# Routing a mixture of experts from the unnormalised residual, with the branch behind the flag and the weights inside the first expert

## The chip, the core and the metric

One core of a Trainium2 chip runs the whole kernel. TensorE (PE) multiplies matrices, VectorE (DVE) and ScalarE (ACT) work elementwise, GpSimd (POOL) does small helper work, and the DMA queue of SyncE (SP) brings weights. The metric is device time in microseconds (us), from one launch; the output must match the reference in fp32.

## The reference

A perceiver layer on 256 tokens of 512 channels (x) and 25088 context rows. Three residual blocks follow one another; the change lies in the third.

```python
x = x + xattn(ctx, ctx, layernorm(x), wi, Wo, bo)      # 25088 keys, 16 tiled heads
x = x + attn(layernorm(x), qK, ..., fK, fV)            # pattention, causal heads, pattention f
x = x + ffn(layernorm(x), w12, w3, gate_w)             # 8 experts, top 2

def ffn(x, w12, w3, gate_w):                           # x: 256 x 512, E = 8, H = 1024
    scores = einsum('btd,ed->bte', x, gate_w)
    topk_scores, topk_idx = top_k(scores, 2)
    topk_probs = softmax(topk_scores)
    h1, h2 = split(einsum('btd,ehd->bteh', x, w12))    # 2 x 1024 hidden
    expert_out = einsum('bteh,edh->bted', silu(h1) * h2, w3)
    return sum_e(weight[e] * expert_out[e])            # weights are 0 but for the two chosen
```

## The kernel before

Each engine has its own program, written in order by hand; they meet at semaphores. `ev(name)` is a semaphore by name, and `then(ins)` on DVE lets the next DVE instruction start only when this one has ended. Tokens lie in two tiles of 128 (`st` = 0, 1; `ST` = 2), channels in four chunks of 128 (`k`; `KC` = 4).

**From the feed-forward to the router.** `f_out` on PE ends the third pattention; DVE adds it to the residual `xres` (L1749), takes mean and variance (L1436, L1437), ACT the root (L1106), DVE writes the normalised `hln` (L1442). PE turns `hln` (L571), ACT copies it out as `hT` (L1114), PE multiplies with the gate (L888). All of it is done tile by tile, and the logits are ready when the second tile is through.

**The router** is a run of DVE operations on tiles of 128 x 16 (two token tiles by eight experts), each under `then`. For n = 0 and 1 it finds the largest logit, its lowest index and a one-hot row (L1795 to L1800), and their sum is `chosen` (L1804). PE counts (L898 to L902) how many tokens before each one chose the same expert, and how many in all. Meanwhile DVE and ACT make the two weights (L1805 to L1812 and the exp L1352). Then DVE sets `flag` (L1818), which says whether an expert has more than 128 tokens, makes `place` (L1820), and one-hot rows `sel` of experts 0 and 1 (L1825, `select`).

**The branch.** Every engine loads `flag` and branches. These inputs take the sparse side. There PE gathers the tokens of two experts at a time (`gather`, L947, from `row_hi` and `row_lo`, the two fp32r parts of `hln`), ACT and DVE copy them out as `xg` (L1367, L1856), and PE starts on the expert.

**An expert** has twelve weight parts. For each, ACT rounds a raw half unit to fp32r (`high`, L1199) and DVE takes the rest (`low`, L1604); parts 0 to 7 meet `xg` in 48 matmuls (L987), parts 8 to 11 meet the hidden rows in 24 (L1020). Four ring places hold parts, so part i waits until PE has used part i-4. Between the two groups ACT takes silu (L1373), DVE gates (L1862), PE turns the hidden rows (L996), ACT and DVE copy them out in two parts (L1377, L1867). For a pair of experts PE also turns `sel` and gathers the next pair; a finished expert's rows are scattered back (L968, L969). SP reloads a weight place once its `low` is done.

`row_lo` is made on POOL (L479). `first_high` and the first `low_part` calls prepare parts 0 to 3 of expert 0 ahead of the branch.

## Time and profile before

| | us |
|---|---|
| median of 3 runs (563.63 to 563.7) | 563.63 |
| the profiled execution's own time | 565.72 |
| its span, first to last instruction | 563.9 |
| PE busy (share of the span) | 505.0 (90%) |
| DVE busy | 425.0 (75%) |
| ACT busy | 328.4 (58%) |
| POOL busy | 36.3 (6%) |
| mean granted TensorE clock | 0.962 |

Times in the rows count from the first instruction of the span. The profiled execution is 1.8 us longer than its span, since starting and ending lie around it, and 2.1 us longer than the median. "L1604" is a line of the kernel before. A clock of 1.00 is 2.4 GHz and one of 0.50 is 1.2 GHz. Busy shares say little here: the kernel goes through stages with different limits, and the router is one in which PE has nearly nothing to do.

### The profile page before, as it was taken

How to read it: one execution, taken by the hardware profiler on the slowest of the kernel's cores; microseconds unless marked ns; L12 is line 12 of the kernel's file. 1: busy time of each engine (PE TensorE's matmuls, PEld its weight loads, DVE VectorE, ACT ScalarE, POOL GpSimd, SP SyncE). 2: the span in 40 equal slices, each digit the busy share in tenths (PEclk: the TensorE clock that was granted, in tenths of full speed). 3: DMA queues.
4: the chain of work that ended last, by engine and by line, in shares of the span. 5: the costliest groups of instructions: out<-in, count | busy, mean ns of one | idle time of the engine just before them, and what ended most of it. 6: DMA issues, size and time to landing. Idle time of an engine off the chain costs nothing.

```text
span 563.9 us, 11010 instructions
## 1 busy us (share of the span) xinstructions
PE 505.0 (90%) x4155; PEld 339.4 (60%) x4155; DVE 425.0 (75%) x704; ACT 328.4 (58%) x638; POOL 36.3 (6%) x109
## 2 busy tenths in 40 slices
PE   5989999999999697489988789894899999999995
PEld 1434544445444254178856568674778888888873
DVE  2377777877778876858664766998888998998994
ACT  2444554455544254645655536983687787888772
POOL 3000000000002300000312000001000000000000
PEclk9999999999999797989999889996899999999999
DMA  8899888888888200416420210378677987986001
GB/s 336 309 350 388 335 324 326 326 325 324 320 346 300 76 1 2 149 76 224 150 74 2 79 71 9 141 298 303 226 285 305 359 305 275 391 312 221 1 1 41
DMA packets 35937, 122.45 MB, mean 217 GB/s; under 512 B 2609, under 2 KB 2609, under 8 KB 31282
## 3 DMA queue, kind: packets, MB, share of 16 engines
q1 hardware_dynamic: 35602, 121.27, 57.7%
q8 instruction: 34, 0.56, 0.4%
q10 hardware_dynamic: 288, 0.52, 0.3%
q14 instruction: 13, 0.11, 0.1%
HBM read 121.26 MB, written 0.52 MB: 216 GB/s over the span
## 4 chain that ended last, share of the span: by engine, by line
PE 46%; DVE 9%; ACT 5%; issue 1%; DVEq 0%; POOL 0%; ACTq 0%
PE score_banks L987 15%; PE bank L1020 8%; PE score_banks L657 2%; PE score_banks L844 2%; PE score_banks L704 2%; PE score_banks L947 2%; PE score_banks L868 2%; DVE w_split L1744 1%; PE bank L667 1%; PE bank L844 1%; PE bank L996 1%; PE bank L537 1%; PE bank L657 1%; ACT arena L1303 1%; PE score_banks L667 1%
## 5 line engine op out<-in xcount | busy, mean ns | idle before, releaser
L1068 ACT ACTIVATE xprobs<-score_banks,small 128x512 f32<-128x512 f32 (+1 forms) x104 | 67.9, 664 | 104.3 <-DVEq L1479 69.3
L1604 DVE TENSOR_TENSOR w_split<-arena,w_split 128x1024 fp32r<-128x1024 f32 x96 | 114.2, 1221 | 6.7 <-ACT w_split L1199 4.5
L1199 ACT ACTIVATE w_split<-arena 128x1024 fp32r<-128x1024 f32 x96 | 100.7, 1060 | 14.8 <-PE score_banks L987 10.5
L491 PE MATMUL bank<-arena,wi_sb 128*64 128x512 f32 (+1 forms) x400 | 93.3, 608 | 6.4 <-DMA arena<-in_ctxT 6.4
L987 PE MATMUL score_banks<-w_split,xg 128*128 128x512 f32 x384 | 88.6, 390 | 1.4 <-ACT xg L1367 1.4
L1488 DVE STREAM_TRANSPOSE xprobsT<-xprobs 128x1024 f32<-128x1024 f32 (+1 forms) x52 | 61.6, 1184 | 34.8 <-ACT xprobs L1068 33.5
L987 PEld LDWEIGHTS score_banks<-w_split,xg 128*128 128x128 f32 x384 | 71.8, 188 | 17.0 <-ACT xg L1367 1.7
L1460 DVE TENSOR_REDUCE small<-score_banks 128x2 f32<-128x1024 f32 (+1 forms) x52 | 57.4, 1139 | 16.2 <-PE score_banks L522 16.1
L491 PEld LDWEIGHTS bank<-arena,wi_sb 128*64 128x64 f32 x400 | 27.0, 140 | 56.1 <-issue 54.8
L522 PE MATMUL score_banks<-k_full,hT 64*32 64x256 f32 (+1 forms) x1664 | 51.7, 382 | 9.4 <-ACT xprobs L1068 8.2
L537 PE MATMUL bank<-xprobsT,v_rows 128*64 128x256 f32 x392 | 48.5, 391 | 0.0
L1020 PE MATMUL bank<-w_split,hidT 128*128 128x512 f32 x192 | 45.7, 394 | 1.1 <-DVE hidT L1867 1.1
L522 PEld LDWEIGHTS score_banks<-k_full,hT 64*32 64x32 f32 x1664 | 28.5, 110 | 29.2 <-issue 17.9
L537 PEld LDWEIGHTS bank<-xprobsT,v_rows 128*64 128x64 f32 x392 | 28.5, 141 | 24.2 <-issue 14.0
L1020 PEld LDWEIGHTS bank<-w_split,hidT 128*128 128x128 f32 x192 | 35.4, 188 | 9.1 <-issue 2.0
L1744 DVE TENSOR_TENSOR w_split<-arena,w_split 128x1024 fp32r<-128x1024 f32 x16 | 19.1, 1222 | 4.6 <-ACT w_split L1298 4.2
L868 PE MATMUL score_banks<-w_split,fT_hi 128*128 128x512 f32 x64 | 20.2, 396 | 2.2 <-DVE fT_lo L1738 1.3
L1068 ACT ACTIVATION_READ_ACCUMULATOR xprobs<-score_banks,small 128x1 f32 x104 | 21.3, 204 | 0.0
L1298 ACT ACTIVATE w_split<-arena 128x1024 fp32r<-128x1024 f32 x16 | 16.6, 1067 | 1.6 <-PE score_banks L868 1.4
L1571 DVE TENSOR_TENSOR w_split<-arena,w_split 128x1024 fp32r<-128x1024 f32 x14 | 16.7, 1219 | 1.1 <-ACT w_split L1181 1.0
L657 PE MATMUL score_banks<-w_split,hT 128*128 128x512 f32 x48 | 13.8, 446 | 4.1 <-DVE hT L1580 4.1
L1051 ACT ACTIVATE k_full<-bank 128x512 f32<-128x512 f32 (+1 forms) x25 | 14.8, 594 | 2.6 <-PE bank L491 2.6
(281 smaller groups left out, 716.6 us busy)
## 6 DMA issues: line engine op xcount, KB each, us to landing
arena<-in_ctxT SPq DMA_DIRECT2D x23, 2048.0 KB, 9.1
arena<-in_w12T SPq DMA_DIRECT2D x32, 1024.0 KB, 6.0
arena<-in_w3T SPq DMA_DIRECT2D x16, 1024.0 KB, 5.7
arena<-in_fKT SPq DMA_DIRECT2D x4, 1024.0 KB, 7.2
arena<-in_fV SPq DMA_DIRECT2D x4, 1024.0 KB, 5.2
arena<-in_ctxT SPq DMA_DIRECT2D x4, 512.0 KB, 6.1
arena<-in_Wo SPq DMA_DIRECT2D x1, 2048.0 KB, 13.3
arena<-in_kKT SPq DMA_DIRECT2D x1, 1024.0 KB, 11.1
```

Source lines behind the costliest of these rows:

```text
L491: last = pe.matmul(kp_bank[b][DH * h:DH * (h + 1), 0:half], wi_sb[:, k, :], ctx_buf[:, b, k, h * half:(h + 1) * half], start=(k == 0), sto ...
L522: last = pe.matmul(score_banks[32 * i:32 * (i + 1), 2 * p + h, 256 * q:256 * q + blocks * group], q_scaled[rows, 32 * qb:32 * (qb + 1)], g ...
L537: last = pe.matmul(of_bank[DH * h:DH * (h + 1), 0:T], v_rows[par][:, part, j * P + DH * h:j * P + DH * (h + 1)], xprobsT[par][:, :, 32 * b ...
L657: last = pe.matmul(bk, hT_split[x][:, k, st * P:(st + 1) * P], w[y], start=(k == 0 and a == 0), stop=(k == KC - 1 and a == 2))
L868: last = pe.matmul(FB[0][st], probs_part[:, n, :], w_split[:, g % 4, part, (n % 2) * C:(n % 2 + 1) * C], start=(n == 0 and a == 0), stop=( ...
L987: last = pe.matmul(SB[2 * half + h], lhs[:, k, :], w[:, part, 512 * h:512 * (h + 1)], start=(k == 0 and n == 0), stop=(k == KC - 1 and n = ...
L1020: last = pe.matmul(y_b, hidT[:, a, j, :], w[:, part, jj, :], start=(j == 0 and n == 0), stop=(j == HT - 1 and n == 2))
L1068: act.activation(xprobs[:, qb, 0:2 * width].rearrange("p (h n) -> p h n", h=2), score_banks[:, 2 * p:2 * p + 2, 256 * q:256 * q + width], ...
L1199: act.activation(w_split[:, i % 4, 0, :], raw, ACT.Copy).then_inc(part_high, 1)
L1460: dve.tensor_reduce(neg_chunk[:, 4 * st + 2 * p:4 * st + 2 * p + 2], banks[:, :, :, 0:width], AX.XY, ALU.max, negate=True).then_inc(max_st ...
L1488: dve.transpose(xprobsT[b][:, tiles, 0:width], xprobs[:, tiles, 0:width]).then_inc(probs_turned, 1)
L1604: return dve.tensor_tensor(w_split[:, i % 4, 1, :], raw, w_split[:, i % 4, 0, :].bitcast(F32), ALU.subtract)
```

## The change

- **Gate scores come from the residual.** The gate is centred once (`gate_centred`: each column less its mean over the channels, from a column sum on PE in the pattention before, and one DVE operation). Then the scores of `xres` differ from those of `hln` only by the positive factor 1/std of a token, which leaves their order alone. PE turns `xres` (L894 of the changed kernel) as soon as it is there, ACT and DVE copy two chunks each, and the statistics and `hln` are made beside that. The factor comes back where the weights need it (`gap` times `rstd`).
- **Ranks come from all differences.** Eight by eight differences of a token's logits, in tiles of 128 x 128; the rank is the number of experts ahead. A tile `tie_won`, made on POOL earlier, settles ties. Rank below 2 is `chosen`.
- **The branch** loads the flag right behind it. The counts are signalled first and the totals after them; `sel` of experts 0 and 1 comes before the flag. The first gather stands ahead of PE's branch, high parts first, into four banks that the first expert does not use for its sums; PE starts on the expert with the first half of `xg`.
- **The weights** are computed inside expert 0: `weight_gap` before its part 4, the exp on ACT behind part 7, `weights` and `route_split` on DVE behind part 7. `sel` of experts 2 to 4 is made behind part 9, that of 5 to 7 ahead of expert 1's part 4.
- `row_lo` moves from POOL to DVE, one tile ahead of `place` and one behind `sel`. Part 1 of expert 0 moves behind the branch on DVE. Several semaphores of the constants become one, and the copies of `ones` and `earlier` move ahead of the root on ACT.

```diff
+            turns_of("p", 0)
+            pe.wait_ge(wo_in, 48)
+            pe.wait_ge(consts_done, MADE["ones"])
+            for k in range(KC):
+                last = pe.matmul(bank[1][:, 0:E], ones[:], gate_sb[:, k, :], start=(k == 0), stop=(k == KC - 1))
+            last.then_inc(ev("gate_summed"), 1)
+            turns_of("p", 1)
...
-            pe.wait_ge(gate_in, 16)
-            for st in range(ST):
-                turn_rows(hln, [T6, T7], "e", [st])
-                pe.wait_ge(ev("hT_done"), ST * TURNS.index("eT") + st + 1)
+            def turn_tokens(st, banks):
+                pe.wait_ge(ev("ff_added"), st + 1)
                 for k in range(KC):
-                    last = pe.matmul(T6[:, st * E:(st + 1) * E], hT[:, k, st * P:(st + 1) * P], gate_sb[:, k, :],
+                    last = pe.transpose(banks[k // 2][:, (k % 2) * P:(k % 2 + 1) * P], xres[:, st, k * P:(k + 1) * P], ident[:])
+                    if k % 2:
...
+            def gate_scores(st):
+                pe.wait_ge(ev("tokens_even"), st + 1)
+                pe.wait_ge(ev("tokens_odd"), st + 1)
+                for k in range(KC):
+                    last = pe.matmul(T6[:, 256 + st * E:256 + (st + 1) * E], hT[:, k, st * P:(st + 1) * P], gate_centred[:, k, :],
                                      start=(k == 0), stop=(k == KC - 1))
-            last.then_inc(ev("logits_ready"), 1)
-            pe.wait_ge(ev("logits_taken"), 1)
+                return last
+            turn_tokens(0, (T6, T7))
+            turn_tokens(1, (bank[0], bank[1]))
...
-            pe.matmul(counts[:, 2, :], ones_r, chosen[:, 0, :], start=True, stop=False)
-            pe.matmul(counts[:, 2, :], ones_r, chosen[:, 1, :], start=False, stop=True).then_inc(ev("counted"), 1)
+            pe.matmul(counts[:, 1, :], earlier_r, chosen[:, 1, :], start=False, stop=True).then_inc(ev("counted"), 1)
+            totals = T6[:, 256 + ST * E:256 + (ST + 1) * E]
+            pe.matmul(totals, ones_r, chosen[:, 0, :], start=True, stop=False)
+            pe.matmul(totals, ones_r, chosen[:, 1, :], start=False, stop=True).then_inc(ev("counted"), 1)
+            first_gather = [bank[0], bank[1], T7, T6]
+            def gather_first():
+                pe.wait_ge(ev("rows_high"), ST)
+                pe.wait_ge(ev("sel_ready"), 1)
+                for part, rows in enumerate((row_hi, row_lo)):
+                    if part:
+                        pe.wait_ge(ev("rows_low"), ST)
+                        pe.wait_ge(ev("flag_ready"), 1)
+                    for k in range(KC):
+                        for st in range(ST):
+                            last = pe.matmul(first_gather[2 * (k // 2) + part][:, (k % 2) * 2 * CAP:(k % 2 + 1) * 2 * CAP],
+                                             rows[:, st, k * P:(k + 1) * P], sel[:, st, 0:2, :].rearrange("p e j -> p (e j)"),
+                                             start=(st == 0), stop=(st == ST - 1))
+                        if k % 2:
+                            last.then_inc(ev("gathered" if part else "gathered_high"), 1)
...
+            gather_first()
...
+                    if first and i % KC == 0:
+                        pe.wait_ge(ev("xg_high"), i // KC + 1)
+                        pe.wait_ge(ev("xg_low"), i // KC + 1)
...
-                pe.wait_ge(ev("rows_low"), ST)
-                pe.wait_ge(ev("sel_ready"), 1)
-                gather(0)
...
+                    if first and i == 7:
+                        second_weight()
...
+            dve.wait_ge(ev("gate_summed"), 1)
+            dve.scalar_tensor_tensor(out=gate_centred, in0=bank[1][:, 0:E].unsqueeze(1).broadcast_to([P, KC, E]), scalar=-1.0 / C,
+                                     in1=gate_sb[:], op0=ALU.mult, op1=ALU.add).then_inc(ev("gate_ready"), 1)
...
             feed_forward_out(0)
+            token_stats(0)
+            then(low_part(0, 0, 0))
             feed_forward_out(1)
-            then(low_part(0, 0, 0))
-            then(low_part(0, 0, 1))
+            tokens_odd(0, T7)
+            tokens_odd(1, bank[1])
+            token_stats(1)
+            token_norm(0)
+            token_norm(1)
...
-            src = logits
-            for n in range(2):
-                then(dve.tensor_reduce(top[n], src, AX.X, ALU.max))
-                then(dve.tensor_tensor(cand, src, wide(top[n]), ALU.is_lt))
-                then(dve.scalar_tensor_tensor(out=cand, in0=cand, scalar=float(E), in1=ids, op0=ALU.mult, op1=ALU.add))
-                then(dve.tensor_reduce(pick, cand, AX.X, ALU.min))
-                then(dve.tensor_tensor(hot[n], ids, wide(pick), ALU.is_equal))
-                if n == 0:
-                    then(dve.scalar_tensor_tensor(out=rest, in0=hot[0], scalar=-BIG, in1=logits, op0=ALU.mult, op1=ALU.add))
-                    src = rest
-            dve.tensor_tensor(chosen[:], hot[0], hot[1], ALU.add).then_inc(ev("chosen_ready"), 1)
-            dve.tensor_tensor(gap, top[1], top[0], ALU.subtract).then_inc(ev("gap_ready"), 1)
...
+            then(dve.tensor_tensor(lead, of_others(logits), over_others(logits), ALU.subtract))
+            dve.wait_ge(ev("tie_steps"), 2)
+            then(dve.scalar_tensor_tensor(out=before_it, in0=lead, scalar=0.0, in1=tie_won, op0=ALU.is_equal, op1=ALU.mult))
+            then(dve.scalar_tensor_tensor(out=before_it, in0=lead, scalar=0.0, in1=before_it, op0=ALU.is_gt, op1=ALU.add))
+            then(dve.tensor_reduce(rank, before_it, AX.X, ALU.add))
+            dve.tensor_scalar(chosen[:], rank, 2.0, None, ALU.is_lt).then_inc(ev("chosen_ready"), 1)
+            def rows_low(st):
+                dve.wait_ge(ev("rows_high"), st + 1)
+                dve.tensor_tensor(row_lo[:, st, :], hln[:, st, :], row_hi[:, st, :].bitcast(F32), ALU.subtract).then_inc(ev("rows_low"), 1)
+            rows_low(0)
...
+            rows_low(1)
+            dve.wait_ge(ev("counted"), 2)
+            then(dve.tensor_reduce(most, T6[:, 256 + ST * E:256 + (ST + 1) * E], AX.X, ALU.max))
+            dve.tensor_scalar(flag[:], most, float(CAP), None, ALU.is_gt).then_inc(ev("flag_ready"), 1)
...
+                    if first and i == 7:
+                        weights()
+                        then(dve.tensor_copy(route_split[:, :, :, 0], route))
+                        dve.tensor_tensor(route_split[:, :, :, 1], route, route_split[:, :, :, 0].bitcast(F32),
+                                          ALU.subtract).then_inc(ev("route_parts"), 1)
+                    if first and i == 9:
+                        for n in range(2, 5):
+                            select(n)
...
-                dve.memset(most, 0.0).then_inc(part_low, 2)
+                dve.memset(most, 0.0).then_inc(part_low, 1)
+                low(0, 0, 1)
                 low(0, 0, 2)
+                gathered_first_low(0)
+                gathered_first_low(1)
                 low(0, 0, 3)
-                then(dve.tensor_copy(route_split[:, :, :, 0], route))
-                dve.tensor_tensor(route_split[:, :, :, 1], route, route_split[:, :, :, 0].bitcast(F32),
-                                  ALU.subtract).then_inc(ev("route_parts"), 1)
-                gathered_low(0)
-                for e in range(2, E):
+                weight_gap()
+                sparse_expert(0, 0, first=True)
+                for e in range(5, E):
```

DVE from `chosen` to the first `sel`, before: the weights and the flag stand between the two.

```order
L1804 TENSOR_TENSOR chosen<-small 128x16
L1805 TENSOR_TENSOR small<-small 128x2
L1807 TENSOR_SCALAR small<-small 128x2
L1808 RECIPROCAL small<-small 128x2
L1809 TENSOR_TENSOR small<-small 128x2
L1810 TENSOR_TENSOR small<-small 128x16
L1811 TENSOR_TENSOR small<-small 128x16
L1812 TENSOR_TENSOR small<-small 128x16
L1817 TENSOR_REDUCE small<-bank 128x1
L1818 TENSOR_SCALAR flag<-small 128x1
L1820 SCALAR_TENSOR_TENSOR small<-chosen,bank 128x16
L1825 TENSOR_SCALAR sel<-slot_id,small 128x128 x4
```

The same engine from the logits on, in the changed kernel (line numbers are its own; `kv` holds the 128 x 128 tiles of differences).

```order
L1881 COPY small<-bank 128x16
L1889 TENSOR_TENSOR kv<-small 128x128
L1891 SCALAR_TENSOR_TENSOR kv<-kv 128x128
L1892 SCALAR_TENSOR_TENSOR kv<-kv 128x128
L1893 TENSOR_REDUCE small<-kv 128x16
L1894 TENSOR_SCALAR chosen<-small 128x16
L1898 TENSOR_TENSOR row_lo<-hln,row_hi 128x512
L1911 SCALAR_TENSOR_TENSOR small<-chosen,bank 128x16
L1904 TENSOR_SCALAR sel<-slot_id,small 128x128 x4
L1898 TENSOR_TENSOR row_lo<-hln,row_hi 128x512
L1917 TENSOR_REDUCE small<-bank 128x1
L1918 TENSOR_SCALAR flag<-small 128x1
```

The router has six operations up to `chosen` instead of thirteen from the logits, the weights are gone from the place, and the two `row_lo` have come in; `sel` stands ahead of the flag.

DVE behind the two `low` parts that follow the branch, before: `route_split`, `xg`, twelve `sel` and parts 4 to 9.

```order
L1604 TENSOR_TENSOR w_split<-arena,w_split 128x1024 x2
L1898 CAST route_split<-small 128x16
L1899 TENSOR_TENSOR route_split<-small,route_split 128x16
L1856 CAST xg<-score_banks 128x512 x2
L1825 TENSOR_SCALAR sel<-slot_id,small 128x128 x12
L1604 TENSOR_TENSOR w_split<-arena,w_split 128x1024 x6
```

DVE of the changed kernel from part 4 of expert 0 on.

```order
L1675 TENSOR_TENSOR w_split<-arena,w_split 128x1024 x4
L1937 TENSOR_SCALAR small<-small 128x2
L1938 RECIPROCAL small<-small 128x2
L1939 TENSOR_TENSOR small<-small 128x2
L1940 TENSOR_TENSOR small<-small 128x16
L1941 TENSOR_TENSOR small<-small 128x16
L1942 TENSOR_TENSOR small<-small 128x16
L1987 CAST route_split<-small 128x16
L1988 TENSOR_TENSOR route_split<-small,route_split 128x16
L1675 TENSOR_TENSOR w_split<-arena,w_split 128x1024 x2
L1904 TENSOR_SCALAR sel<-slot_id,small 128x128 x6
```

Eight small operations now stand between part 7 and part 8, and six `sel` between part 9 and the gating (the next row, L1976).

ACT in the first expert, before.

```order
L1367 ACTIVATE xg<-score_banks 128x512 x2
L1385 ACTIVATE sel_now<-sel 128x512
L1199 ACTIVATE w_split<-arena 128x1024 x6
L1373 ACT_TABLE_LOAD
L1373 ACTIVATE arena<-score_banks 128x512 x2
```

And in the changed kernel.

```order
L1413 ACTIVATE xg<-bank 128x512 x2
L1451 ACTIVATE sel_now<-sel 128x512
L1247 ACTIVATE w_split<-arena 128x1024 x4
L1434 ACT_TABLE_LOAD
L1434 ACTIVATE small<-small 128x2
L1247 ACTIVATE w_split<-arena 128x1024 x2
L1439 ACT_TABLE_LOAD
```

The load of the exp table and the exp have come between parts 7 and 8. They stood ahead of the flag before.

## Rows read from the trace of the kernel before

**Rows 1.** Chain of waits by line, 400 us to the end.
```profile
...
by line: PE score_banks L987 50.8%; PE bank L1020 27.3%; PE score_banks L947 3.5%; PE bank L996 3.5%; PE bank L968 2.4%; PE bank L969 2.3%; DVE hidT L1867 2.1%; ACT hidT L1377 1.8%; issue 0.8%; ACT L1373 0.8%; ACT w_split L1199 0.6%; DVEq L
```

**Rows 2.** Chain of waits, 376 to 419 us: start, us, what.
```profile
...
393.41 3.77 PE score_banks L947 x16
...
398.59 8.45 PE score_banks L987 x36
...
410.06 0.70 DVE arena L1862
...
412.97 5.70 PE bank L1020 x24
```

**Rows 3.** Timeline, second token tile after the feed-forward: start, us, engine, line.
```profile
...
380.56 0.74 DVE L1749 SCALAR_TENSOR_TENSOR xres<-score_banks,small,xres 128x512 f32<-128x512 f32 x1
...
382.81 0.55 DVE L1442 TENSOR_SCALAR hln<-xres,small 128x512 f32<-128x512 f32 x1
```

**Rows 4.** Timeline of DVE, 384 to 400 us.
```profile
...
386.73 0.18 DVE L1786 COPY small<-bank 128x16 f32<-128x16 f32 x1 [0.97 <-PE bank L888]
...
387.14 1.08 DVE L1797 TENSOR_TENSOR small<-small 128x16 f32<-128x16 f32 x1
388.26 0.18 DVE L1798 SCALAR_TENSOR_TENSOR small<-small 128x16 f32<-128x16 f32 x1
...
390.14 0.18 DVE L1804 TENSOR_TENSOR chosen<-small 128x16 fp32r<-128x16 f32 x1
...
392.08 0.15 DVE L1818 TENSOR_SCALAR flag<-small 128x1 int32<-128x1 f32 x1
...
392.35 0.87 DVE L1825 TENSOR_SCALAR sel<-slot_id,small 128x128 fp32r<-128x128 f32 x4
...
393.40 2.36 DVE L1604 TENSOR_TENSOR w_split<-arena,w_split 128x1024 fp32r<-128x1024 f32 x2
...
397.20 1.29 DVE L1856 CAST xg<-score_banks 128x512 fp32r<-128x512 f32 x2 [1.14 <-PE score_banks L947]
```

**Rows 5.** Timeline of POOL at the same time.
```profile
...
385.70 2.49 POOL L479 TENSOR_TENSOR row_lo<-hln,row_hi 128x512 fp32r<-128x512 f32 x2 [80.30 <-ACT row_hi L1349]
```

**Rows 6.** Timeline of PE: gate scores, counts, first turn of the hidden rows.
```profile
...
382.11 1.06 PE L888 MATMUL bank<-gate_sb,hT 128*128 128x8 f32 x8 [0.69 <-ACT hT L1114]
...
390.41 0.35 PE L898 MATMUL bank<-chosen,counters 128*128 128x8 f32 x1 [3.78 <-issue]
...
410.81 0.66 PE L996 MATMUL bank<-ident,arena 128*128 128x128 f32 x4 [1.06 <-DVE arena L1862]
```

**Rows 7.** Timeline of ACT inside the first expert.
```profile
...
405.76 1.06 ACT L1199 ACTIVATE w_split<-arena 128x1024 fp32r<-128x1024 f32 x1 [0.35 <-PE score_banks L987]
...
408.14 1.28 ACT L1373 ACT_TABLE_LOAD   x1
```

**Rows 8.** Windows of 1 us: busy per engine, granted clock, DMA share, GB/s.
```profile
...
383.00:384.00 1.00, 0.75 (x6) 0.49 (x5) 1.00 (x2) 0.00 (x0) 0.00 (x0) 1.00 0.95 401
384.00:385.00 1.00, 0.31 (x3) 0.24 (x2) 0.97 (x2) 0.89 (x3) 0.00 (x0) 0.50 1.09 451
...
397.00:398.00 1.00, 0.16 (x1) 0.00 (x0) 0.80 (x2) 0.80 (x2) 0.00 (x0) 0.68 1.00 418
```

**Rows 9.** Chain of waits, feed-forward scores of both tiles.
```profile
...
325.40 7.38 PE score_banks L844 x24
...
334.63 5.73 PE bank L844 x24
```

**Rows 10.** Timeline of PE while the projection's softmax is turned.
```profile
...
315.29 0.75 PE L674 MATMUL bank<-ident,arena 128*128 128x128 f32 x4 [1.36 <-ACT arena L1203]
```

**Rows 11.** Timelines of DVE and PE in the second expert.
```profile
...
421.61 4.86 DVE L1604 TENSOR_TENSOR w_split<-arena,w_split 128x1024 fp32r<-128x1024 f32 x4
...
429.11 0.68 DVE L1862 TENSOR_TENSOR arena<-arena,score_banks 128x512 f32<-128x512 f32 x1
...
430.30 0.60 PE L996 MATMUL bank<-ident,arena 128*128 128x128 f32 x4
```

220 lines of the change are left out of this document (136 added, 84 removed).

## The prediction

> **What bounds the kernel now.** Read the chain of waits first. From 400 us to the end it lies on PE's matmuls (L987 50.8%, L1020 27.3%) with a few per cent for turns and copies [rows 1]: once the experts run, a microsecond won ahead of them reaches the end, unless the experts spend it. Ahead of them the chain is a relay of short steps, and the timelines of its engines give the steps.
>
> Four points hold it together. The second tile's residual is added from 380.56 [rows 3]. The logits are copied at 386.73, `chosen` ends at 390.32, the flag at 392.23, `sel` at 393.22 [rows 4]. The gather takes 393.41 to 397.18 and the first expert starts at S = 398.59 [rows 2]. Its gating starts at G = 410.06, and the second group of matmuls at 412.97 [rows 2].
>
> Then read the granted clock: 1.00 at 383, 0.50 from 384, and back up during 397 [rows 8]. It fell 4 us after PE had run out of dense work, so the gather ran at 1.2 GHz.
>
> **Up to the logits.** One `low` stands now between the two residual adds: about 0.1 us less than before, so the second add still ends near 381.1 (0.74 each [rows 3]). PE turns the tile (0.66 for four [rows 6]) to 381.8; ACT and DVE copy halves meanwhile. Two groups of gate scores at 1.06 [rows 6] end near 383.9, just as the clock fell before. DVE is later: its last copy ends near 382.3, and statistics, root and reciprocal took 1.5 before (from the add's end at 381.30 to `hln` at 382.81 [rows 3]). With both `hln` behind (0.55 each, the first half hidden under ACT's root) that gives 384.4. So the copy starts near 384.4 instead of 386.73: **-2.3**.
>
> **The router.** Before, copy to `chosen` took 386.73 to 390.32, 3.59 us. It holds a stall: the first two-input operation took 1.08 and its likes 0.18 [rows 4]; it ended at 388.22, just after POOL's `row_lo`, at 388.19 [rows 5]. That 0.9 goes, since POOL has nothing there now. The step of a small operation is 0.21 (nine from 388.26 to 390.14 [rows 4]). Of the new six, two are small and four have 128 elements. No row has their broadcast form; the nearest is L1825, 128 x 128, four in 0.87. I take 0.31 each, from the slope between 128 x 16 (0.18) and 128 x 1024 (1.18, half of 2.36 [rows 4]). Sum 0.42 + 1.24 = 1.66; bounds 1.3 (as L1825) and 2.9 (0.62 each, double). `chosen` ends near 386.05: **-4.3** in all.
>
> The Trainium skill ("SBUF — State Buffer", on the shared port pair) says that DVE and GpSimd take this pair exclusively and the loser blocks fully. The trace agrees, by the 1.08 beside 0.18.
>
> **To `sel`, the flag and S.** PE's counts start at once and give their first signal after about 0.8 (three, 0.2 apart, 0.35 each [rows 6]). Under that DVE makes `row_lo` of one tile (0.7, by the same size in [rows 3]). Then `place` 0.2 and `sel` 0.87: `sel` ends near 388.0, **-5.2**. `row_lo` of the second tile (0.65), the maximum and the flag (0.35) end at 388.9. Branching takes from nothing up to 1.17 (flag 392.23, next `low` 393.40, with `sel` in between [rows 4]); I take 0.8, so 389.7. Two `low` (2.36) and one copy of `xg` (0.65, half of 1.29 [rows 4]) give S = 392.8. The gather, 388.2 plus at most 3.77, is in by 392.0, ahead of that copy. So S comes **5.7 us earlier**, and DVE, not the gather, sets it. Part 3 is ready at 394.7, S + 1.9, and PE wants it at S + 4.2 (six matmuls a part, 36 in 8.45 [rows 2]).
>
> **Inside the first expert** DVE and ACT give some back. From S times run as before as long as PE's use of parts releases them: part 8 on ACT started at S + 7.2 [rows 2, 7]. Now the exp stands in front. Part 7 ended 0.35 ahead of that, at S + 6.8; a table load is 1.28 [rows 7], the exp 0.2: ready at S + 8.3. DVE has ended part 7 by then. `weight_gap` (8 x 0.21 = 1.7) fits ahead of part 4: done at S + 3.5, and PE wants part 4 at S + 5.6. But eight steps of 0.205 (1.65), parts 8 and 9 (2.45), and six `sel` (1.25) follow the exp, so the gating starts at S + 13.6 instead of S + 11.5 (410.06 less 398.59): **+2.2**. ACT's silu (part 8 to S + 9.4, part 9 to S + 10.5, the silu table to S + 11.8) is not last. G = 406.4, net **-3.6**.
>
> The silu load of before ends at 409.42 and the gating, which needs the silu, starts 0.64 later [rows 2, 7]: a silu fits in between and nothing else. The Trainium skill ("ScalarE: Activation LUTs", What ACT_TABLE_LOAD costs) puts a switch at 2.66, load and drain. By the page the new gating would come some 1.4 later, by the row it does not.
>
> **The second expert.** Six `sel` (1.25) now precede its part 4. Before, parts 4 to 9 ran from 421.61 nearly without pause to gating at 429.11 and PE turned the hidden rows at 430.30, 0.5 after the gating's end [rows 11]. Gating 1.0 later ends near 430.8: PE stalls **+0.5** (bounds 0 and 1.2).
>
> **The clock.** PE's 48 matmuls end at S + 11.2 = 404.0, and the hidden turn comes at G + 0.75 = 407.2: an idle stretch of 3.2 us, which was 1.06 [rows 6], and then turns only until 409.3. Idle and light time together are 5.3 us. The one ahead of the router lowered the clock after 4 us [rows 8]; the short one did not, as the 24 matmuls took 5.70 [rows 2]. I expect the clock to fall. Price: the first 24 matmuls behind a light stretch took 7.38, the next 5.73 [rows 9]: 1.65. Some of PE's return falls on the turns, so I take **+1.2**; bounds 0 and 5.7 (all 24 at half rate).
>
> **At no cost.** The gate's column sum (8 records, 1.06 [rows 6]) lies in the 1.36 in which PE waits for ACT [rows 10]; uncovered it is 1.1. Centring (0.2) goes ahead of a `low` of 1.2 in a stretch where PE takes 1.8 for a part (7.38 over four [rows 9]). `tie_won` on POOL lies beside dense matmuls. SP's loads for expert 2 wait for `low` 1, which ends some 3 us earlier; nothing is queued ahead of them. POOL's sum of Wo now waits for the gate's small load too, issued right behind Wo and needed only after the loop over the context.
>
> **Sum.** -3.6 + 0.5 + 1.2 = **-1.9**. On the profiled execution 565.7 becomes 563.8; the medians lie 2.1 lower, so 563.63 becomes **561.7**.
>
> **Rivals.** *The clock does not fall* in the gap (for it: with a few tenths less on DVE the stretch resembles the short one; against: it is three times as long): -3.1, 560.5. *It falls also in the pause between gather and S*, or the half rate reaches into the second expert: 1.7 more (the 1.65 above), 563.4. For it: the gather now ends sooner and PE waits 1 to 1.5 us for `xg`; against: it waited 1.4 before, and the clock had just risen [rows 2, 8]. *The router is not shorter as meant*: operations over four-dimensional broadcasts cost double (+1.2), 562.9. *A table switch holds ACT longer than its load*: with a wait as long as the load (1.28 [rows 7]) at the exp, DVE's eight steps and the gating come 1.3 later, 563.0; against it: no such wait stands behind the silu load. This is the rule of the page on ScalarE named above. *Slower*: the clock stays at half through the 24 matmuls of L1020 and on; 24 are 5.7 extra, so -3.1 + 5.7 = +2.6, 566.2. It decides from the point where more than 13 dense matmuls' worth, 3.1 us, is lost. Against it: the clock returned about 4 us after the gather began [rows 2, 8].
>
> **How the numbers follow.** Main case 0.50, no fall 0.19, second fall 0.15, dear router 0.05, longer switch 0.03, slower 0.08. A measurement of this kernel tells 0.2% (1.1 us) from no change. Faster by more: nearly all of the main case, no fall, a little of the rest, 0.71. Within: 0.20. Slower: 0.09. The range takes no fall with a smaller stall at its lower end (560.1), and second fall with a late branch at its upper (563.9).
>
> **What would show it.** Copy of the logits near 384.4 and `chosen` near 386.1, no stall on POOL. `sel` ending near 388.0; the first L1037 near 392.8, released by DVE's copy. Gating 13.6 behind it, with DVE busy all the way from the exp. An idle PE of over 3 us before the turn, and a clock of 0.50 at the first L1070 matmuls. A gating of the second expert that PE waits 0.5 for. The prediction is wrong if the branch costs more than 1.2, if four-dimensional operations cost over 0.6, or if the clock keeps full rate or loses it for long.

## The result, and the profile after

The changed kernel took 563.25 us (median of 20 executions, 559.72 to 564.82), the kernel before, timed beside it, 564.8 (20 executions, 563.26 to 565.9). The ratio is 0.9968 with a 95% interval of 0.9957 to 0.9979, some 1.8 us faster; the two medians lie 1.55 apart. The prediction said 561.7 from 563.63, a ratio of 0.9966. The sum came out near. Its terms fit less well: the clock's loss was at another place and larger, the gain up to the first expert was smaller, and the losses for order and stall were smaller too. That these misses partly offset each other is luck.

Four points make the executions comparable. A is the start of the second residual add, S the start of the first expert's 48 matmuls, G the start of its gating, N the end of its 24 matmuls behind the turn (start plus duration). A itself wanders by up to two microseconds between the profiled executions (378.72 to 380.77), from things ahead of it, so all stretches below count from A or S.

The timeline of DVE in the kernel after, router and branch; it answers [rows 4] and [rows 5]:

```profile
384.56 0.17 DVE L1881 COPY small<-bank 128x16 f32<-128x16 f32 x1
384.77 0.29 DVE L1889 TENSOR_TENSOR kv<-small 128x128 f32<-128x128 f32 x1
...
386.07 0.17 DVE L1894 TENSOR_SCALAR chosen<-small 128x16 fp32r<-128x16 f32 x1
...
387.45 0.87 DVE L1904 TENSOR_SCALAR sel<-slot_id,small 128x128 fp32r<-128x128 f32 x4
...
389.03 0.15 DVE L1918 TENSOR_SCALAR flag<-small 128x1 int32<-128x1 f32 x1
390.25 0.06 DVE L2018 MEMSET small<- 128x1 f32 x1 [1.07 <-issue]
390.26 2.36 DVE L1675 TENSOR_TENSOR w_split<-arena,w_split 128x1024 fp32r<-128x1024 f32 x2
392.54 1.28 DVE L1922 CAST xg<-bank 128x512 fp32r<-128x512 f32 x2
```

The logits are copied at 384.56 (forecast 384.4), the 128-element operations take 0.29 each (0.31), `chosen` ends at 386.24 (386.05), `sel` at 388.32 (388.0), the flag at 389.18 (388.9). The idle 1.07 behind the flag, released by nothing but issue, is the branch (0.8). A was 380.62 here, 380.56 before, so all of it can be compared directly.

The timeline of PE in the same stretch, for [rows 6] and the gather and experts of [rows 2]:

```profile
386.30 0.37 PE L916 MATMUL bank<-chosen,counters 128*128 128x8 f32 x1 [2.40 <-DVE chosen L1894]
...
388.47 2.05 PE L935 MATMUL bank<-sel,row_hi 128*128 128x256 f32 x8 [0.94 <-DVE sel L1904]
390.31 1.91 PE L935 MATMUL bank<-sel,row_lo 128*128 128x256 f32 x8
393.32 13.23 PE L1037 MATMUL score_banks<-w_split,xg 128*128 128x512 f32 x48 [1.10 <-issue]
409.48 0.66 PE L1046 MATMUL bank<-ident,arena 128*128 128x128 f32 x4 [2.93 <-DVE arena L1976]
...
411.64 5.71 PE L1070 MATMUL bank<-w_split,hidT 128*128 128x512 f32 x24 [0.29 <-DVE hidT L1981]
```

S is 393.32: 12.70 behind A, against 18.03 before [rows 2, 3], a gain of 5.3. But the 48 matmuls take 13.23, not 11.15 as before:

```profile
398.59 11.15 PE L987 MATMUL score_banks<-w_split,xg 128*128 128x512 f32 x48 [1.43 <-ACT xg L1367]
```

And the pause ahead of the first turn is 2.93, where it was 1.06 [rows 6]. The windows of the granted clock (us, busy of PE, PEld, DVE, ACT, POOL, then the clock, DMA share, GB/s) say why the 48 matmuls are slow:

```profile
383.00:384.00 1.00, 0.91 (x9) 0.81 (x8) 0.93 (x5) 0.29 (x1) 0.00 (x0) 1.00 0.99 393
384.00:385.00 1.00, 0.00 (x0) 0.00 (x0) 0.93 (x4) 0.94 (x2) 0.00 (x0) 0.55 1.05 401
...
395.00:397.00 2.00, 2.00 (x6) 1.51 (x6) 1.24 (x8) 0.69 (x1) 0.00 (x0) 0.50 0.71 205
397.00:398.00 1.00, 1.00 (x5) 0.75 (x4) 0.59 (x1) 0.37 (x1) 0.00 (x0) 0.62 0.97 410
...
406.00:409.00 3.00, 0.55 (x3) 0.12 (x1) 3.00 (x9) 2.01 (x3) 0.00 (x0) 1.00 0.81 302
409.00:412.00 3.00, 2.23 (x18) 1.98 (x19) 1.97 (x4) 1.83 (x3) 0.00 (x0) 1.00 0.94 304
```

The clock falls at 384, as before [rows 8], and comes back during 397 to 398, as before. Before, that was some 0.9 us ahead of S. Now S lies 4.4 us ahead of it, so the first 4.4 us of the expert, some nine of its 48 matmuls, run at 1.2 GHz. The prediction put the loss into the pause ahead of the turn. There the clock stays at 1.00, through the pause (406 to 409) and the turns.

ACT at the exp, for [rows 7], and DVE behind it:

```profile
402.23 1.28 ACT L1434 ACT_TABLE_LOAD   x1
403.52 0.20 ACT L1434 ACTIVATE small<-small 128x2 f32<-128x2 f32 x1
```

```profile
397.40 1.23 DVE L1675 TENSOR_TENSOR w_split<-arena,w_split 128x1024 fp32r<-128x1024 f32 x1 [0.93 <-ACT w_split L1247]
...
403.75 0.17 DVE L1937 TENSOR_SCALAR small<-small 128x2 f32<-128x2 f32 x1 [0.29 <-ACT small L1434]
...
405.30 2.35 DVE L1675 TENSOR_TENSOR w_split<-arena,w_split 128x1024 fp32r<-128x1024 f32 x2
407.57 1.26 DVE L1904 TENSOR_SCALAR sel<-slot_id,small 128x128 fp32r<-128x128 f32 x6
408.74 1.28 DVE L1976 TENSOR_TENSOR arena<-arena,score_banks 128x512 f32<-128x512 f32 x2
```

G = 408.74, S + 15.4 (forecast S + 13.6, before S + 11.5). The order of work is the forecast one: exp, eight steps, two `low`, six `sel`, gating. DVE idles ahead of part 4 (the 0.93), since PE at half rate releases places late. The exp starts 0.01 behind the end of its table load, so the rival of a longer switch is out. The Trainium skill ("ScalarE: Activation LUTs", What ACT_TABLE_LOAD costs) adds a drain of about 1.38 to each switch; these rows don't show one.

### The profile page after: what moved, and what is told of

The parts are those of the page before. It is cut to its first block, busy times and chain, and to the rows that moved or that the text cites. A ratio compares the mean times of both kernels' runs of the same rounds, so it can differ in the third digit from the quotient of the medians.

```text
span 562.8 us, 11027 instructions
## 1 busy us (share of the span) xinstructions
PE 506.6 (90%) x4163; PEld 340.9 (61%) x4163; DVE 425.6 (76%) x709; ACT 327.9 (58%) x638; POOL 34.1 (6%) x101
## 4 chain that ended last, share of the span: by engine, by line
PE 45%; DVE 10%; ACT 4%; issue 2%; POOL 0%; DVEq 0%; ACTq 0%
PE score_banks L1037 15%; PE bank L1070 8%; PE score_banks L658 2%; PE score_banks L850 2%; PE score_banks L705 2%; DVE w_split L1818 2%; PE bank L668 1%; PE score_banks L874 1%; PE score_banks L993 1%; PE bank L1046 1%; PE bank L850 1%; PE bank L658 1%; PE bank L538 1%; ACT w_split L1346 1%; ACT arena L1351 1%
## 5 line engine op out<-in xcount | busy, mean ns | idle before, releaser
L1037 PE MATMUL score_banks<-w_split,xg 128*128 128x512 f32 x384 | 90.9, 396 | 1.1 <-issue 1.1
L1037 PEld LDWEIGHTS score_banks<-w_split,xg 128*128 128x128 f32 x384 | 73.2, 192 | 17.6 <-issue 1.6
L1070 PE MATMUL bank<-w_split,hidT 128*128 128x512 f32 x192 | 45.7, 393 | 1.1 <-DVE hidT L1981 1.1
L1070 PEld LDWEIGHTS bank<-w_split,hidT 128*128 128x128 f32 x192 | 35.4, 188 | 9.1 <-issue 2.0
L658 PE MATMUL score_banks<-w_split,hT 128*128 128x512 f32 x48 | 13.8, 448 | 4.1 <-DVE hT L1651 4.1
```

What stands on the lines that cost most here:

```text
L658: last = pe.matmul(bk, hT_split[x][:, k, st * P:(st + 1) * P], w[y], start=(k == 0 and a == 0), stop=(k == KC - 1 and a == 2))
L1037: last = pe.matmul(SB[2 * half + h], lhs[:, k, :], w[:, part, 512 * h:512 * (h + 1)], start=(k == 0 and n == 0), stop=(k == KC - 1 and n = ...
L1070: last = pe.matmul(y_b, hidT[:, a, j, :], w[:, part, jj, :], start=(j == 0 and n == 0), stop=(j == HT - 1 and n == 2))
```

## Experiments

The measure A to N of the kernel before is 418.67 less 380.56 = 38.11 [rows 2, 3]. This table is worked out from the timelines of all runs; the ratio is to the kernel before. The pause is the time for which PE is idle right ahead of the first turn of the hidden rows.

| run | A to S | 48 matmuls | S to G | pause | 24 matmuls | A to N | ratio (95% interval) |
|---|---|---|---|---|---|---|---|
| before | 18.03 | 11.15 | 11.47 | 1.06 | 5.70 | 38.11 | 1 |
| after | 12.70 | 13.23 | 15.42 | 2.93 | 5.71 | 36.73 | 0.9968 (0.9957 to 0.9979) |
| after, again | 12.69 | 13.28 | 15.47 | 2.93 | 5.70 | 36.76 | 0.9958 (0.9941 to 0.9974) |
| weights ahead | 15.63 | 11.15 | 11.88 | 1.47 | 5.70 | 36.11 | 0.9972 (0.9960 to 0.9985) |
| `row_lo` on POOL | 14.14 | 11.14 | 13.33 | 2.93 | 7.15 | 38.34 | 1.0002 (0.9986 to 1.0017) |
| gather behind branch | 13.46 | 11.37 | 13.56 | 2.93 | 7.39 | 38.13 | 0.9990 (0.9977 to 1.0002) |
| normed scores | 15.99 | 13.32 | 15.52 | 2.93 | 5.70 | 40.10 | 1.0034 (1.0023 to 1.0044) |
| extra matmuls in router | 12.39 | 11.13 | 13.33 | 2.93 | 6.68 | 35.40 | 0.9944 (0.9924 to 0.9963) |
| same, in kernel before | 16.63 | 12.78 | 13.10 | 1.07 | 5.72 | 38.36 | 1.0002 (0.9990 to 1.0015) |
| extra matmuls in pause | 12.70 | 13.32 | 15.50 | 1.50 | 5.71 | 36.81 | 0.9973 (0.9958 to 0.9987) |
| `sel` early | 12.72 | 13.21 | 14.22 | 1.76 | 5.72 | 35.57 | 0.9956 (0.9937 to 0.9975) |
| extra and weights ahead | 15.65 | 11.13 | 11.86 | 1.47 | 5.69 | 36.10 | 0.9965 (0.9952 to 0.9979) |
| all three | 12.40 | 11.14 | 12.58 | 0.75 | 5.73 | 33.60 | 0.9909 (0.9890 to 0.9928) |

The ratio times 564.6 and the difference in A to N agree within some 1.0 us for every run, and within 0.7 us for all but the changed kernel's second profile. So the stretch A to N holds most of what sets these kernels apart.

### 1. The weights ahead of the flag again

```diff
@@ DVE
+            weight_gap()
+            weights()
+            then(dve.tensor_copy(route_split[:, :, :, 0], route))
...
             dve.wait_ge(ev("chosen_ready"), 1)
...
-                    if first and i == 7:
-                        weights()
...
@@ ACT
+            act.wait_ge(ev("gap_ready"), 1)
+            act.activation(second, gap, ACT.Exp).then_inc(ev("second_ready"), 1)
...
-                    if first and i == 7:
-                        second_weight()
```

> The changed kernel with the weights (eight operations for the gap, exp, eight for the weights and route_split) moved out of the first expert to the place between the first row_lo and place, as they stood before the change. Theory (the weights inside the first expert cost 1.65 on DVE behind the exp, and ahead of the flag they cost all their steps plus the exp): sel, flag and the start of the first expert come 3.3 to 3.7 us later, the gating comes 13.7 instead of 15.4 behind that start, so the time is 1.5 to 2.0 us above the changed kernel. Rival (the place does not matter, since DVE is the bound in both): within 0.5 us of it. Second rival (clock): the later start falls after the clock's return, the 48 matmuls take 11.2 instead of 13.2, and the time equals or beats the changed kernel.

S comes 2.9 later than in the changed kernel and G lies 3.5 nearer to it. The time can't be told apart: 0.9972 against 0.9968 with overlapping intervals, and A to N is even 0.6 shorter. So the first theory, 1.5 to 2.0 us more, is refuted, and the second rival, the clock, is what happened. The timeline of its PE and one window:

```profile
392.60 1.65 PE L935 MATMUL bank<-sel,row_lo 128*128 128x256 f32 x8
395.62 11.15 PE L1037 MATMUL score_banks<-w_split,xg 128*128 128x512 f32 x48 [1.37 <-issue]
```

```profile
393.00:394.00 1.00, 1.00 (x8) 1.00 (x6) 1.00 (x2) 0.97 (x2) 0.00 (x0) 0.60 0.00 0
```

The low half of the gather takes 1.65, less than the 1.91 at half rate, because the clock came back inside it, at about 393.8 (a mean of 0.60 over 393 to 394), and the 48 matmuls are at full rate. So putting the weights inside the first expert, one of the changes of which the title speaks, brings nothing measurable here. With them inside, S comes 2.9 earlier, but the clock comes back 3.3 later (A + 17.1, and here A + 13.8), so the expert starts in the slow clock.

### 2. `row_lo` back on POOL

```diff
@@ POOL
+            for st in range(ST):
+                pool.wait_ge(ev("rows_high"), st + 1)
+                pool.tensor_tensor(row_lo[:, st, :], hln[:, st, :], row_hi[:, st, :].bitcast(F32),
+                                   ALU.subtract).then_inc(ev("rows_low"), 1)
@@ DVE
-            rows_low(0)
...
-            rows_low(1)
```

> The changed kernel with both row_lo back on POOL. Theory (a two-input operation on DVE waits until POOL has ended its own): the first difference operation, started near 384.8, lasts until POOL ends its two row_lo near 387.2, so chosen comes 2 us later, DVE saves one row_lo of 0.6 behind sel, and the time is 1.0 to 1.8 us above the changed kernel. Rival (POOL costs DVE nothing): the difference operation stays at 0.29 and the time is 0.6 below the changed kernel.

Timelines of its POOL and DVE, and four windows, the first of them ahead of S:

```profile
383.85 2.53 POOL L484 TENSOR_TENSOR row_lo<-hln,row_hi 128x512 fp32r<-128x512 f32 x2 [47.92 <-ACT row_hi L1405]
```

```profile
383.88 1.39 DVE L1893 TENSOR_TENSOR kv<-small 128x128 f32<-128x128 f32 x1
385.30 1.23 DVE L1895 SCALAR_TENSOR_TENSOR kv<-kv 128x128 f32<-128x128 f32 x1
386.56 0.29 DVE L1896 SCALAR_TENSOR_TENSOR kv<-kv 128x128 f32<-128x128 f32 x1
```

```profile
393.00:394.00 1.00, 0.50 (x3) 0.23 (x3) 1.00 (x3) 0.00 (x0) 0.00 (x0) 0.74 0.81 147
...
405.00:407.00 2.00, 0.00 (x1) 0.00 (x0) 2.00 (x6) 1.47 (x3) 0.00 (x0) 1.00 0.77 324
407.00:408.00 1.00, 0.06 (x1) 0.07 (x1) 1.00 (x4) 0.00 (x0) 0.00 (x0) 0.58 0.53 141
408.00:412.00 4.00, 4.00 (x19) 3.81 (x20) 2.46 (x4) 2.24 (x4) 0.00 (x0) 0.50 0.63 231
```

Two operations take 1.39 and 1.23 instead of 0.29 while POOL works, and the third, behind POOL's end at 386.38, takes 0.29 again. POOL's row stands for two operations, 383.85 to 385.12 and 385.08 to 386.38, and each of the two on DVE ends some 0.15 behind one of them. That is 2.04 in two stalls, where the kernel before had one of 0.9. The Trainium skill ("SBUF — State Buffer", on the shared port pair) calls it an exclusive lock that the loser waits out; the trace agrees, by these two rows. A to S grows by only 1.44, since DVE no longer makes `row_lo` itself.

The clock is back at about 393.5 (A + 13.8), ahead of S at A + 14.14, so the expert runs at the full clock. But with 48 matmuls at full rate and then the pause of 2.93, the clock falls to 0.50 behind it, and the 24 matmuls take 7.15. That is the fall that the prediction had. Gating to N is 10.87, against 8.61 in the changed kernel: it costs 2.3, of which 1.4 in the matmuls and 0.8 in the turns. The time is some 1.9 us above the changed kernel's, near the 1.0 to 1.8 expected, but in part by luck: DVE's stall gives the 1.44 up to S, and then 2.1 less in the first expert and 2.3 more behind its gating nearly cancel, which the theory did not have.

### 3. PE's first gather behind its branch

```diff
-            gather_first()
...
             with pe.If(crowded < 1):
+                gather_first()
                 sparse_expert(0, 0, first=True)
```

> Puts PE's first gather of columns behind PE's branch on the flag instead of ahead of it. Theory of the prediction (the branch on the flag costs each engine some 1.07 us, and DVE, not PE, sets the first expert's start): the gather's high parts start at the flag + 1.1 us, the low parts end 2 us (full clock) to 4 us (half clock) behind; first expert's start moves 0.5 to 1.5 us back if the gather's end then sets it; ratio 0.998 to 1.000. Rival (DVE's lows set the start and the gather has that much slack): start unmoved against the second residual add (+12.7 us), ratio 0.997.

Timelines of its DVE and of its PE:

```profile
389.93 2.36 DVE L1675 TENSOR_TENSOR w_split<-arena,w_split 128x1024 fp32r<-128x1024 f32 x2
392.97 0.69 DVE L1922 CAST xg<-bank 128x512 fp32r<-128x512 f32 x1 [0.67 <-PE bank L935]
```

```profile
408.06 1.12 PE L1044 MATMUL bank<-ident,arena 128*128 128x128 f32 x4 [2.93 <-DVE arena L1976]
...
411.04 7.39 PE L1068 MATMUL bank<-w_split,hidT 128*128 128x512 f32 x24
```

One of its windows:

```profile
394.00:395.00 1.00, 1.00 (x5) 0.83 (x6) 1.00 (x2) 0.00 (x0) 0.00 (x0) 0.91 0.99 418
```

DVE waits 0.67 for the gather, and S comes 0.76 later. In the changed kernel it had no such wait, so DVE set S there. But PE now goes from the gather into the expert without a pause (1.10 in the changed kernel), and the clock is back at about 394.2 (a mean of 0.91 over 394 to 395), 4.2 us behind the gather's start at 390.03. In the changed kernel the gather began at 388.47 and the clock came back 9.3 us later, near 397.8. The 48 matmuls take 11.37, and the clock falls behind the pause of 2.93 (7.39). A loss at one place is exchanged for one at another. S moved and the ratio is 0.9990, as the theory said.

### 4. The scores on the normalised tokens again

```diff
@@ PE
-                pe.wait_ge(ev("ff_added"), st + 1)
+                pe.wait_ge(ev("ln_done"), normed("e", st))
...
-                    last = pe.transpose(banks[k // 2][:, (k % 2) * P:(k % 2 + 1) * P], xres[:, st, k * P:(k + 1) * P], ident[:])
+                    last = pe.transpose(banks[k // 2][:, (k % 2) * P:(k % 2 + 1) * P], hln[:, st, k * P:(k + 1) * P], ident[:])
@@ ACT
+            layer_norm_std("e", 1)
             tokens_even(0, T6)
             tokens_even(1, bank[0])
-            layer_norm_std("e", 1)
@@ DVE
-            tokens_odd(0, T7)
-            tokens_odd(1, bank[1])
             token_stats(1)
             token_norm(0)
             token_norm(1)
+            tokens_odd(0, T7)
+            tokens_odd(1, bank[1])
...
-                dve.tensor_tensor(gap, gap, rstd, ALU.mult)
+                dve.tensor_scalar(gap, gap, 1.0, None, ALU.mult)
```

> Undoes the scores on the unnormalised residual alone: the gate's turns read the normalised tokens and wait for the layer norm, the gap is multiplied by 1.0. Theory of the prediction (the logits wait for the layer norm's tail on DVE): logits copied some 2.2 us later after the second residual add than in the changed kernel (6.1 instead of 3.9 us), and all behind it with them; time 1.5 to 2.2 us over the changed kernel, ratio to the kernel before 1.000 to 1.001 if the clock takes nothing more. Rival (the time lies in the gather of the tokens' columns and DVE's lows, the logits have slack): within 0.5 us of the changed kernel, ratio 0.997.

Timeline of its PE:

```profile
382.64 1.33 PE L894 MATMUL bank<-ident,hln 128*128 128x128 f32 x8 [2.83 <-DVE hln L1841]
383.90 3.55 PE L903 MATMUL bank<-small,hT 128*128 128x8 f32 x16
```

The logits are copied at 387.49, A + 7.23 instead of A + 3.94: 3.3 later, more than the 2.2 expected, and so is everything behind. PE waits 2.83 for `hln`, the clock falls ahead of its 16 gate matmuls, and these take 3.55, not the 1.92 of the changed kernel: 1.6 more, which covers what was not expected. The undo is not the kernel before, though. There the first tile was normalised ahead of the second residual add, and the logits came at A + 6.17. Here both tiles are normalised behind it, and they come 1.1 later still. So the 3.3, and a time above that of the kernel before, are the price of this order with the clock on top. They are not what the part brings: in the changed kernel the logits come 2.2 earlier than in the kernel before.

### 5. Extra matmuls in PE's waits

These have 384 columns and write a bank that holds nothing needed. In the changed kernel 29 of them stand in the router: 5 behind the first tile's turns, 3 behind the second's, 10 behind the gate scores, 5 behind the counts, 6 behind the gather. One of the five places:

```diff
             gate_scores(1).then_inc(ev("logits_ready"), 1)
+            for _ in range(10):
+                pe.matmul(SB[3][:, 0:3 * P], ident_r[:], mask_r[:], start=True, stop=True)
```

> The changed kernel with 29 extra matmuls of 384 columns on PE, results never read, in the places where PE waits in the router: 5 behind the first turned tile, 3 behind the second, 10 behind the gate scores, 5 behind the counts, 6 behind the gather. Theory (the first expert's 48 matmuls took 13.2 instead of 11.2 because the clock had fallen at 384): the granted clock stays 1.00 from 380 to the first expert, the gather takes 1.9 instead of 3.8, the 48 matmuls 11.2, and the time is 1.5 to 2.2 us below the changed kernel. Rival (the first expert is bound by DVE and ACT, so a faster PE only waits longer at the gating): within 0.5 us of it. Second rival (the extra matmuls delay the counts or the gather): above it by 0.3 to 1.

In the kernel before, in PE's waits of its own router (4 behind the feed-forward, 3 behind each tile's turns, 17 behind the gate scores and 7 behind the counts: 34, where the expectation says 31), but not behind the gather:

> The kernel before with extra matmuls of 384 columns in the router's waits of PE and nothing else changed (31 in all). Theory of the clock (half clock between the gate and the first expert lengthens the gather from 1.9 to 3.8 us, and the gather's end sets the first expert's start there): granted clock 1.00 throughout, gather some 1.9 us, first expert starts 1.9 us earlier, ratio to the kernel before 0.996 to 0.997. Rival (DVE or the branch is as late as PE there, so that the clock costs nothing before the expert): the gather is shorter, the start the same, ratio 1.000.

In the changed kernel, 8 in the pause ahead of the first turn alone:

> The changed kernel with 8 extra matmuls of 384 columns in PE's pause of 2.93 us ahead of the first hidden turn. Theory as the profile of the changed kernel shows it (no fall in the pause there, the clock's cost lies in the first expert): time equal to the changed kernel's, ratio 0.9965 to 0.9975. Rival (the theory of the prediction: the clock falls in the pause, in most executions though not in the one profiled): 0.8 to 1.4 us less than the changed kernel, ratio 0.9945 to 0.9955.

Timeline of PE with the router's extra matmuls, and one window:

```profile
386.79 1.20 PE L943 MATMUL bank<-sel,row_hi 128*128 128x256 f32 x8 [0.17 <-DVE sel L1914]
387.82 1.12 PE L943 MATMUL bank<-sel,row_lo 128*128 128x256 f32 x8
...
391.64 11.13 PE L1047 MATMUL score_banks<-w_split,xg 128*128 128x512 f32 x48 [1.65 <-issue]
...
407.97 6.68 PE L1080 MATMUL bank<-w_split,hidT 128*128 128x512 f32 x24
```

```profile
407.00:409.00 2.00, 2.00 (x10) 1.81 (x10) 1.72 (x2) 1.59 (x3) 0.00 (x0) 0.50 0.76 285
```

The gather shrinks to 2.15 and S hardly moves (12.39), since DVE sets it. The expert runs at full rate, and S to G is 13.33, where the prediction had 13.6. So half clock costs the changed kernel 2.1 of its 15.4. Then the fall behind the pause takes back 1.1 (gating to N 9.68 instead of 8.61). Net 1.3 in the profile, less than the 1.5 to 2.2 expected, since the fall moved. The ratio, 0.9944, lies as far below that of the changed kernel, but the two intervals overlap a little.

The kernel before did not gain. Its PE and clock:

```profile
396.37 12.78 PE L995 MATMUL score_banks<-w_split,xg 128*128 128x512 f32 x48 [1.76 <-ACT xg L1375]
```

```profile
396.00:398.00 2.00, 1.63 (x5) 1.33 (x6) 2.00 (x11) 0.25 (x1) 0.00 (x0) 0.68 0.97 401
398.00:400.00 2.00, 2.00 (x6) 1.55 (x5) 0.62 (x4) 0.94 (x1) 0.00 (x0) 0.50 0.62 258
```

S did come 1.4 earlier, as that theory said. Then the clock fell during the first expert, behind waits of 1.03 and 1.76 around the gather that I had not filled, and the 48 matmuls took 12.78. The theory's mechanism holds there, its number does not: a fall avoided at one place came at the next.

In the pause alone the extra matmuls bring nothing that can be told (0.9973), as the profile after had said: no fall there, nothing to save. The changed kernel once more, for a second profile:

> The changed kernel once more, for a second profiled execution. If the places of the clock's fall and return belong to the program, the first expert's 48 matmuls take 13.2 us and the first 4.4 us of them lie at granted clock 0.50, and the pause ahead of the hidden turn is not followed by a fall; if they differ from one execution to the next, one of these differs, while the stretch from the second residual add to the first expert's start stays at 12.7 us.

It shows 13.28, 2.93 and 5.70 (first 13.23, 2.93 and 5.71), so the place of the loss is the same in both profiled executions. It need not be so in all of them: 4 of the 20 timed executions ran at a mean clock of 0.968 or 0.973 instead of 0.962 to 0.964, and took 559.7 to 561.8 us.

### 6. The selections of experts 2 to 4 earlier

```diff
+                    if first and i in (4, 5):
+                        for n in ((2, 3), (4,))[i - 4]:
+                            select(n)
...
-                    if first and i == 9:
-                        for n in range(2, 5):
-                            select(n)
```

> The changed kernel with the six sel of experts 2 to 4 moved from behind part 9 to ahead of parts 4 and 5, where DVE idled 0.93 and 0.87 us for ACT. Theory (DVE's queue alone sets the first gating): the gating starts 1.2 us earlier, bound then by DVE's part 9 and by the silu within 0.1 us of each other, and the time is 1.0 to 1.3 us below the changed kernel. Rival (ACT's two table loads set the gating): no change. Second rival (the idle time is needed, parts 4 and 5 come later): PE waits for part 4, no gain.

The six `sel` took DVE's idle time ahead of parts 4 and 5. S to G went from 15.42 to 14.22, by 1.2, and so did A to N. The ratio of 0.9956 is lower too, but not clear of the changed kernel's interval. Timeline of its PE, with the shorter pause:

```profile
406.41 0.66 PE L1046 MATMUL bank<-ident,arena 128*128 128x128 f32 x4 [1.76 <-DVE arena L1976]
```

### 7. Combinations

Extra matmuls in the router together with the weights ahead:

> Weights, exp and the split of the routing weights ahead of the places and the flag, as the kernel before has them, together with the extra matmuls in the router's waits. Theory (moving the weights into the first expert brings forward its start and holds its gating back by about as much): time equal to that of the extra matmuls with the changed order of weights, ratio to the kernel before 0.9935 to 0.9955; in the profile next expert's start 35 to 36 us behind the second residual add. Rival (with the clock kept up, the earlier start is a net gain of some 1 us): 1 us or more over that run, ratio 0.996 to 0.997.

A to N is 36.10, equal to the weights ahead alone and 0.7 over the extra matmuls alone. The clock still fell, in the longer wait of 3.41 for `sel`, which the extra matmuls did not cover, but was back before S. The distance to the extra matmuls alone is 1.2 us, as the rival said, and the ratio of 0.9965 lies outside the theory's range; but the intervals overlap, so whether the weights inside gain something once the clock is kept up stays open.

Router's extra matmuls, early `sel` and 8 extra matmuls in the pause:

> Both helpful edits together (extra matmuls in PE's waits of the router, the six selections of experts 2 to 4 ahead of parts 4 and 5) and 8 more extra matmuls of 384 columns in PE's pause ahead of the first hidden turn. Theory of the clock (a fall costs where PE works at half clock, and PE's own work in its waits keeps it up): granted clock 1.00 from the second residual add to the end of the first expert, the first expert's 48 matmuls 11.1 us, the next expert's group of 24 some 5.7, next expert's start at the second residual add + 34.7 us; time 559.8, ratio 0.991 to 0.993. Rival (the two parts hide each other, since both only shorten DVE's and PE's shared path once): like the better of the two alone, ratio 0.9945 or more. Rival (the extra matmuls in the pause push the hidden turn back): next expert no earlier than in the run with the router's extra matmuls alone.

Timeline of its PE:

```profile
391.43 11.14 PE L1047 MATMUL score_banks<-w_split,xg 128*128 128x512 f32 x48 [1.65 <-issue]
402.41 1.58 PE L1063 MATMUL bank<-mask_r,ident_r 128*128 128x384 f32 x8
404.74 0.66 PE L1056 MATMUL bank<-ident,arena 128*128 128x128 f32 x4 [0.75 <-DVE arena L1989]
...
406.90 5.73 PE L1083 MATMUL bank<-w_split,hidT 128*128 128x512 f32 x24 [0.29 <-DVE hidT L1994]
```

The median is 559.76 and the ratio 0.9909, by which it is 5.1 us under the kernel before and some 3.3 under the changed one. The single edits give 1.33 and 1.16 in A to N, together with the fill 3.13, 0.64 beyond their sum. Of this 1.06 is the fall behind the pause that no longer comes (gating to N 8.62 instead of 9.68), less 0.41 by which the early `sel` bring less at full clock (S to G 12.58 after 13.33). Whether the eight matmuls are needed for it is not shown: from the end of the 48 matmuls to the turn there are only 2.2 us now, and no run leaves the eight out.

## Why the prediction was right, point by point

- **Up to the logits, -2.3**: measured -2.2 (384.56). The undo cost more, 3.3, by the clock and by its order of work.
- **The router, no stall**: `chosen` -4.1 (forecast -4.3), four operations at 0.29 (0.31). That the stall is POOL's is shown by `row_lo` on POOL, which brought it back. No run undoes the shorter way to the ranks alone; its share rests on the steps in the rows.
- **S, -5.7**: -5.3. By the working's own times it was -5.8 (398.59 less 392.8). Of the 0.5 that is missing 0.27 is the branch (1.07 for the 0.8 taken) and 0.2 lay already on `chosen`. That DVE, not the gather, sets S is shown by the gather behind the branch and by the router's extra matmuls.
- **Gating +2.2**: 13.33 instead of 11.47 at full clock, +1.9. In the changed kernel it is 15.42, since the term left out the clock: the first expert was taken at full rate from S.
- **The clock, +1.2 in the pause**: this step failed as to place. No fall came there in two profiled executions, and the sign that it named, a clock of 0.50 at the first L1070 matmuls, did not show. The loss is 2.1, inside the first expert. The working took the clock's return as tied to the gather ("about 4 us after the gather began") and so as ahead of S. It came 9.3 us behind the gather's start in the changed kernel, where PE pauses 1.10 between gather and S, and 4.2 us behind it without that pause (gather behind the branch). With `row_lo` on POOL (a pause of 0.50) it was 3.9, with the weights ahead (1.37) 3.0. That the pause does it is not shown: the kernel before had one of 1.43 and its clock was back within it. What sets the return stays open. The price of a fall in the pause, where it did come, was 1.1, 2.3 and, behind the branch, 2.5 (gating to N 11.11), so 1.2 was its lower end.
- **The second expert, +0.5**: +0.24 (from N to the next turn 11.87, before 11.63), half of the size, and at another place. PE did not wait for the gating ahead of the turn. It waited inside the second expert's 48 matmuls (11.28 from 417.18, before 11.04) for part 4, which DVE makes behind the six `sel`; the gating came 0.5 later, not 1.0.
- **The sum**: -5.33 + 1.86 + 2.09 = -1.38 to N, then 0.24 and 0.06 of A, -1.1 in the span. The forecast of -1.9 had 0.4 too much gain, 0.9 too little for the clock, and 0.6 too much for order and stall: 0.7 apart in the profiled execution. The ratio says -1.8 with an interval of 1.2 to 2.4, nearer to the forecast. Part of this is luck: without the four executions at the higher clock the mean lies 1.25 under that of the kernel before, close to the profile's 1.1.
- **Rivals**: "It falls also in the pause between gather and S" is the nearest to what happened, and its reason for (PE waits 1 to 1.5 us for `xg`) held: 1.10. But no second fall came; the clock had not yet returned. It was priced at 1.7, and measured 2.1. It was also put on top of the fall in the pause ahead of the turn, and took its place: no profiled execution here had both. No fall at all is what all three edits together showed, with the six `sel` out of the way as well.

## What to carry to other kernels

When a serial stretch with an idle PE gets shorter, look where the granted clock returned before: work pulled ahead of that moment runs at 1.2 GHz, and here 2.1 of 5.3 us went that way. The moment isn't fixed: it was A + 17.1 in both kernels and A + 13.8 to 13.9 with the weights ahead, `row_lo` on POOL or the gather behind the branch, so it has to be read again after each edit. Price an edit from the stretch where the released time is used. A part of a change can look like a clear gain there (the weights inside, S 2.9 earlier) and be worth nothing measurable in the whole. And an edit that undoes one part must restore the order that stood there before, or it measures something else (the scores). Filling PE's waits can move a fall of the clock instead of removing it, so look at every wait on the way, the last one ahead of the dense work too.

## What was not expected of the hardware

- **Where the clock falls.** In the kernel before with extra matmuls it fell at 396.7, with no wait of PE between the counts and the expert longer than 1.76. With a pause of 2.93 ahead of the turns it fell when all or nearly all 48 matmuls before had run at 1.00 (three runs, 7.15, 7.39 and 6.68 for the 24), and it did not when they had begun at 0.50 (the changed kernel twice, and the normed scores, 5.70 to 5.71). A pause of 1.47 behind 48 matmuls at 1.00 brought no fall in two runs. Whether the slow beginning matters here, and why, is not settled.
- **A branch right behind its flag** leaves DVE idle for 1.07 to 1.09 in all runs with it. In the kernel before `place` and `sel` stood between flag and branch, and from the flag's end to the next `low` it was 1.17 all the same [rows 4]: only 0.17 of idle time was left behind `sel`, so most of the branch's time passed beside them.
- **Each of POOL's operations can hold one of DVE's.** The two `row_lo` of 2.53 together cost DVE 2.04. In the kernel before a similar pair of 2.49 [rows 5] cost 0.9, since DVE's first two-input operation came only at 387.14, beside the second of them. With extra matmuls in the kernel before the logits came 0.8 earlier, DVE met both (0.69 and 1.22 for what takes 0.18), and `chosen` gained only 0.2.
